# Local attention in shifted stages: TensorE's order, where a job's squares are taken, and one copy in place of four

**Trace summary.** The page is one execution under the profiler, slowest core; times in us unless marked ns, Lnnn a source line. Parts: engine busy times, 40 slices in busy tenths (PEclk is TensorE's granted clock), DMA queues, the critical chain, the costliest instruction groups (busy, mean ns, idle before and its releaser), DMA issues. The chain is left out here.

```text
span 6204.0 us, 161424 instructions
## 1 busy us (share of the span) xinstructions
PE 5057.0 (82%) x63808; PEld 2746.5 (44%) x63808; DVE 3565.5 (57%) x5172; ACT 3480.0 (56%) x10701; POOL 2018.9 (33%) x1438
## 2 busy tenths in 40 slices
PE   7888887777767888888888888888888888888887
PEld 3333333222224445545554455445545544554453
DVE  5677666333335556655666566555656565665564
ACT  3444444233225666666666666666666666666665
POOL 2122211000004444444444444344444444444441
PEclk9999998777678999999999999998999999999998
DMA  1000000000013233333333333333333333333332
GB/s 40 0 0 0 0 0 21 0 0 0 0 58 75 66 70 70 81 81 71 70 74 83 73 71 73 77 79 69 71 70 88 76 69 70 76 85 70 70 70 79
DMA packets 197293, 340.19 MB, mean 55 GB/s; under 512 B 63568, under 2 KB 63568, under 8 KB 195024
## 3 DMA queue, kind: packets, MB, share of 16 engines
q1 hardware_dynamic: 196560, 330.14, 22.5%
HBM read 34.19 MB, written 6.29 MB: 7 GB/s over the span
## 5 line engine op out<-in xcount | busy, mean ns | idle before, releaser
L376 ACT ACTIVATE c_Pb<-c_S,c_nb 128x64 f32<-128x64 f32 x3072 | 914.4, 323 | 477.9 <-DVE c_nb L665 476.4
L342 POOL TENSOR_TENSOR c_F<-c_tAB 128x1024 f32<-128x1024 f32 x384 | 905.9, 2359 | 8.8 <-DVE c_tAB L646 8.5
L646 DVE SCALAR_TENSOR_TENSOR c_tAB<-c_PA,c_WP,c_base 128x1024 f32<-128x1024 f32 x384 | 492.9, 1284 | 662.1 <-ACT c_sq L361 652.7
L330 POOL TENSOR_TENSOR c_Pb<-c_Pb,c_rs 128x512 f32<-128x512 f32 x384 | 400.0, 1042 | 1449.1 <-DVE c_rs L673 1449.1
L334 POOL TENSOR_TENSOR c_sq<-c_sq 128x512 f32<-128x512 f32 x384 | 486.6, 1267 | 1068.3 <-ACT c_sq L361 1068.3
L661 DVE COPY c_VO<-c_PB 128x512 f32<-128x512 f32 x384 | 265.2, 691 | 938.3 <-PE c_PB L479 938.3
L470 PE MATMUL c_PD<-c_sq,c 128*128 128x512 f32 x768 | 525.6, 773 | 332.7 <-DVE c_F L653 323.1
L376 ACT ACTIVATION_READ_ACCUMULATOR c_Pb<-c_S,c_nb 128x1 f32 x3072 | 665.9, 217 | 0.0
L519 PE MATMUL c_S<-c_PTs,c_VE 64*64 64x32 f32 x10752 | 442.8, 224 | 207.7 <-DVE c_PTs L679 198.9
L519 PEld LDWEIGHTS c_S<-c_PTs,c_VE 64*64 64x64 f32 x10752 | 404.8, 139 | 366.3 <-issue 366.3
L389 ACT ACTIVATE c_OT<-c_S 64x256 f32<-64x256 f32 x1536 | 542.8, 377 | 23.2 <-PE c_S L519 10.5
(11 more groups left out here) (247 smaller groups left out, 9515.2 us busy)
## 6 DMA issues: line engine op xcount, KB each, us to landing
c_QK<-c_F SPq DMA_DIRECT2D x3072, 64.0 KB, 2.0
c_VE<-c_VO SPq DMA_DIRECT2D x384, 128.0 KB, 2.6
c_VE<-c_VO SPq DMA_DIRECT2D x384, 96.0 KB
c_stage<-in_w_heads SPq DMA_DIRECT2D x24, 256.0 KB, 4.2
c_WT<-in_w_tails SPq DMA_DIRECT2D x6, 1024.0 KB, 5.9
a_W<-in_w_level SPq DMA_DIRECT2D x1, 3335.5 KB, 10.6
c_WT<-in_w_tails SPq DMA_DIRECT2D x6, 537.5 KB, 3.7
b_W<-in_w_level SPq DMA_DIRECT2D x1, 3133.0 KB, 10.2
```

Source lines behind the costliest of these rows:

```text
L330: nc.gpsimd.tensor_tensor(p, p, rs[:, n % 2, :].unsqueeze(2).broadcast_to([P, HS, KEYS]), ALU.mult).then_inc(*p_ready.up())
L342: nc.gpsimd.tensor_tensor(F[:, j % 2], tAB[:, j % 2, 0], tAB[:, j % 2, 1], ALU.add).then_inc(*rotated.up())
L376: e = nc.scalar.activation(Pb[:, n % 2, i, :], S[:, n % 2, r, c * KEYS:(c + 1) * KEYS], ACT.Exp, bias=nb[:, n % 2, r * PS + c:r * PS + c + ...
L646: nc.vector.scalar_tensor_tensor(out=tAB[:, kind, half], in0=bank[:, :].unsqueeze(1).broadcast_to([P, 2, SEQ]), scalar=WP[:, 2 * kind + ha ...
```

**Old kernel.**

| What | Value |
|---|---|
| Median of 3 runs | 6201.04 us (6194.84 to 6217.79) |
| Profiled execution, its span | 6205.79 us, 6204.0 us |
| Busy: TensorE, VectorE, ScalarE, GpSimd | 82%, 57%, 56%, 33% |
| Granted TensorE clock, 2400 to 3200 us | 0.93 |
| `sumsq` matmuls of a stage, line 470, at 4134.70 us | 1.12 us |
| `out_copy`, line 389, four in a stage | 377 ns each |
| `pt_copy`, line 679, at 4141.07 us | 0.68 us |

**Computes.**

```python
x = attn_layer(shift_tokens(x), Wqkv[i], q_scale[i], k_scale[i], Wo[i]) + x   # for i in range(6)
x = ffn_layer(shift_tokens(x), ln_g[i], ln_b[i], W1[i], b1[i], W2[i], b2[i]) + x

def attn_layer(x, Wqkv, qs, ksc, Wo):
    q, k, v = jnp.split(x @ Wqkv, 3, -1)             # 16 heads of 64
    q = l2norm(q) * qs
    k = l2norm(k) * ksc
    q = q * cos * scale + rotate_half(q) * sin * scale
    k = k * cos * inv + rotate_half(k) * sin * inv
    out = local_attention(q, k, v)                   # windows of 32 queries, 64 keys, softmax
    return out @ Wo

def ffn_layer(x, g, bln, W1, b1, W2, b2):
    mu = x.mean(-1, keepdims=True)
    var = ((x - mu) ** 2).mean(-1, keepdims=True)
    xn = (x - mu) / jnp.sqrt(var + 1e-05) * g + bln
    a, gate = jnp.split(xn @ W1 + b1, 2, -1)
    return a * jax.nn.gelu(gate, approximate=False) @ W2 + b2
```

**Change tried.** On TensorE a stage now has the order scores, value products, value projection, first half of the job's projection, sum of squares of the job before, second half, and last the transposes of this stage's own probabilities. The squares are taken one stage later, after the products instead of before them. VectorE takes the maxima first, finishes the job before with `finish`, and copies the transposed probabilities with `pt_copy` last. The value products write each window parity into a bank of its own, so that one instruction of ScalarE copies what four did. The variance of the normalisation moves from `PA` to a bank of `S`, and pieces of the feed-forward move by a stage or within one.

```diff
 
                 def step(n, now, nxt, prev, new, fresh):
                     jb, tb = job_before(n, now, nxt)
-                    v, tv = v_unit(n - 1, now, nxt) if n else (None, None)
-                    if n % 2 and tv:
+                    v, tv = v_unit(n, now, nxt)
+                    if v % 2 and tv:
                         shift_values(v // 4, v % 4 // 2, tv)
                     if tb:
                         permute(jb, tb)
@@ -343,8 +343,9 @@
 
                 def step(n, now, nxt, prev, new, fresh):
                     j, tj = job(n, now, nxt)
-                    if tj:
-                        add_squares(j, tj)
+                    jb, tb = job_before(n, now, nxt)
+                    if tb:
+                        add_squares(jb, tb)
                     if now:
                         normalise(n, now)
                     if tj:
@@ -355,7 +356,7 @@
             @block.scalar
             def _(act):
                 def square(j, half, turn):
-                    act.wait_ge(*projected.nth(2 * j + half + 1, turn))
+                    act.wait_ge(*prods.nth(2 * j + half + 1, turn))
                     if j or not turn.first:
                         act.wait_ge(*(added if half else summed).nth(j, turn))
                     nc.scalar.activation(sq[:, half], (PB if half else PA)[:, :], ACT.Square).then_inc(*squared.up())
@@ -383,12 +384,8 @@
                     if i == 0 and not turn.first:
 
                         act.wait_ge(*wo_done.nth(PS * side + PS - PAIRS, turn))
-                    for r in range(2):
-                        for e in range(2):
-                            rows = slice(64 * (r ^ e), 64 * (r ^ e) + 64)
-                            mm = nc.scalar.activation(OT[rows, PS * side:PS * side + PS, e, 2 * i:2 * i + 2, :],
-                                                      S[rows, n % 2, r, :].rearrange("p (c j s q) -> p c j s q", c=PS, j=2, s=2)[:, :, :, e, :], ACT.Copy)
-                    mm.then_inc(*po_copied.up())
+                    nc.scalar.activation(OT[:, PS * side:PS * side + PS, :, 2 * i:2 * i + 2, :].rearrange("p c e j q -> p e c (j q)"),
+                                         S[:, n % 2, :, 0:PS * KEYS].rearrange("p e (c k) -> p e c k", c=PS), ACT.Copy).then_inc(*po_copied.up())
 
                 def norm_squares(turn):
                     act.wait_ge(*cen_done.nth(1, turn))
@@ -396,7 +393,7 @@
 
                 def norm_root(turn):
                     act.wait_ge(*var_done.nth(1, turn))
-                    nc.scalar.activation(csq[:, :], PA[:, :], ACT.Ln, bias=col["eps5"]).then_inc(*lnv.up())
+                    nc.scalar.activation(csq[:, :], S[:, 1, 1, :], ACT.Ln, bias=col["eps5"]).then_inc(*lnv.up())
                     act.wait_ge(*lnv.nth(1, turn))
                     nc.scalar.activation(rstd[:, :], csq[:, :], ACT.Exp, scale=-0.5).then_inc(*rstd_ready.up())
 
@@ -412,27 +409,27 @@
                     nc.scalar.preload_act_table_set("natural_log_exp_and_others")
 
                 def step(n, now, nxt, prev, new, fresh):
-                    j, tj = job(n, now, nxt)
                     jb, tb = job_before(n, now, nxt)
                     m, tm = back(n, 1, now, prev)
-                    if prev and n == 3:
-                        norm_squares(prev)
-                    if prev and n in (4, 5):
-                        gate_copy({4: 0, 5: 2}[n], prev)
                     if tb:
-                        inverse_norm(jb, tb)
-                    if tj:
-                        square(j, 0, tj)
-                        square(j, 1, tj)
-                    if prev and n == 3:
-                        norm_root(prev)
+                        square(jb, 0, tb)
+                        square(jb, 1, tb)
                     if now:
                         exp(n, now)
-                    if prev and n == 4:
+                    if prev and n == 5:
                         gate_copy(1, prev)
                     if tm:
                         out_copy(m, tm)
+                    if tb:
+                        inverse_norm(jb, tb)
+                    if prev and n == 2:
+                        norm_squares(prev)
+                    if prev and n == 3:
+                        norm_root(prev)
+                    if prev and n == 4:
+                        gate_copy(0, prev)
                     if prev and n == 5:
+                        gate_copy(2, prev)
                         gates(prev)
 
                 nc.scalar.preload_act_table_set("natural_log_exp_and_others")
@@ -448,19 +445,20 @@
                     nc.tensor.matmul(bank[:, :], WL[:, w], xh[:, x], start=False, stop=False)
                     nc.tensor.matmul(bank[:, :], WH[:, w], xl[:, x], start=False, stop=True).then_inc(*projected.up())
 
-                def both(j, turn):
+                def first(j, turn):
                     if j == 0:
                         pe.wait_ge(*shifted.nth(2, turn))
                     if turn.seq == 0 and j % 2 == 0:
                         pe.wait_ge(*split.nth(j + 2, Turn(turn.layer, 0, 1)))
                     if j or not turn.first:
-                        pe.wait_ge(*prods.nth(2 * j, turn))
+                        pe.wait_ge(*squared.nth(2 * j - 1, turn))
                     proj(j, 0, turn, PA)
 
-                    if turn.first and 3 < j < 7:
-                        pe.wait_ge(*v_put.nth(j - 3, turn))
-                    elif not turn.first or j == 7:
-                        pe.wait_ge(*v_put.nth((j - 3) if j > 3 else (j + 5) - NS, turn))
+                def second(j, turn, v, tv):
+                    if tv:
+                        pe.wait_ge(*v_put.nth(v + 1, tv))
+                    elif j:
+                        pe.wait_ge(*squared.nth(2 * j, turn))
                     proj(j, 1, turn, PB)
 
                 def sumsq(j, turn):
@@ -469,8 +467,12 @@
                         pe.wait_ge(*finished.nth(j, turn))
                     nc.tensor.matmul(PD[:, :], ones_head, sq[:, 0], start=True, stop=True).then_inc(*summed.up())
 
-                def v_proj(v, turn):
+                def v_proj(v, turn, j, tj):
                     side, i = divmod(v, TILES)
+                    if tj:
+                        pe.wait_ge(*squared.nth(2 * j, tj))
+                    elif v == 5:
+                        pe.wait_ge(*squared.nth(2 * JOBS, turn))
                     if turn.seq == 0 and i == 0:
                         pe.wait_ge(wv_in[side].sem, turn.layer * 16 + 16)
                     at = turn.seq * (SEQ + 1) + i * TILE
@@ -516,7 +518,7 @@
                             v, k = window(4 * i + b)
                             for r in range(2):
                                 rows, out = slice(64 * r, 64 * r + 64), 64 * (r ^ b % 2)
-                                mm = nc.tensor.matmul(S[out:out + 64, n % 2, r, c * TILE + WIN * b:c * TILE + WIN * b + WIN],
+                                mm = nc.tensor.matmul(S[out:out + 64, n % 2, b % 2, c * KEYS + WIN * (b // 2):c * KEYS + WIN * (b // 2) + WIN],
                                                       v[rows, side, k, c * DH:(c + 1) * DH], PTs[rows, c, WIN * b:WIN * b + WIN], start=True, stop=True)
                     mm.then_inc(*pv_done.up())
 
@@ -535,9 +537,11 @@
                     pe.wait_ge(*x1_ready.nth(2, turn))
                     nc.tensor.matmul(PC[:, :], const.cen, x1s[:, 0:SEQ], start=True, stop=True).then_inc(*cen_done.up())
 
-                def variance(turn):
+                def variance(turn, now):
+                    if now:
+                        pe.wait_ge(*exps.nth(4, now))
                     pe.wait_ge(*csq_ready.nth(1, turn))
-                    nc.tensor.matmul(PA[:, :], ones_mean, csq[:, :], start=True, stop=True).then_inc(*var_done.up())
+                    nc.tensor.matmul(S[:, 1, 1, :], ones_mean, csq[:, :], start=True, stop=True).then_inc(*var_done.up())
 
                 def gate(c, turn):
                     f, m = FCH[c]
@@ -565,61 +569,51 @@
 
                 def step(n, now, nxt, prev, new, fresh):
                     j, tj = job(n, now, nxt)
+                    jb, tb = job_before(n, now, nxt)
                     v, tv = v_unit(n, now, nxt)
                     m, tm = back(n, 1, now, prev)
-                    if tj:
-                        both(j, tj)
                     if now:
                         scores(n, now)
                     if tm:
-                        turn_probs(m, tm)
+                        if prev and n == 4:
+                            pe.wait_ge(*lnv.nth(1, prev))
+                        values(m, tm)
+                    if tv:
+                        v_proj(v, tv, j, tj)
                     if prev:
-                        if n == 0:
-                            out_proj(0, prev)
-                        if n == 1:
-                            out_proj(3, prev)
-                        if n == 2:
-                            out_proj(6, prev)
```

(78 more changed lines are left out.)

**Predicted.** TensorE's instruction order was taken as the bound: eight 8.4 us stages (67 us) plus single-stage parts make an 80 us turn against 89, 430 us less over 48 turns; with some kept back, 5840 us, between 5690 and 6050.

**After the run.** New time over old: 0.9087, so faster.

The kernel after the change takes 5643.9 us (median of 4 runs, 5632.92 to 5658.38) against 6209.41 us (4 runs, 6194.84 to 6232.8) before: a ratio of 0.9087, 95% interval 0.905 to 0.9125, 565 us less.

The account below looks back on a forecast made before the run.

Parts of the forecast that it names:

- the copy of the values waiting for a projection that stood late on TensorE: VectorE idles 544 us of 2500 before copying the values, its projection standing behind the sum of squares and the previous job's finish.
- The sum of the prediction: Eight plain stages, 67 us, plus parts of some stages give an 80 us turn against 89; 430 us less in 48 turns.
- stages at the lower clock level: Some of the 430 us gain was kept back for stages in which TensorE runs at its lower clock level.
- The plain stage: From one start of the value products to the next, TensorE and VectorE work in series was summed to 8.4 us.
- handing over: Some 0.4 us added to each plain stage for passing work between engines.
- parts of single stages: Ahead of the first projection: output projections 2.2 us, feed-forward matmuls 0.9, GELU with table loads some 4, VectorE's hidden work some 4.
- GELU and table loads: Feed-forward work that only some stages have, put at some 4 us on the path in front of the first projection.
- The two output projections: On TensorE ahead of the first projection: two take 1.1 us, and four were counted at 2.2 us.
- The rival: Serial chain from scores to copying meets lower-clock TensorE: stage near 12 us, 6400 us in all; slower given chance 0.08.

**Why the forecast had the direction right, the mechanism in part, and the size too small.**

**The main cause.** Two waits went out of the loop that runs through VectorE's products. The products of a job no longer wait for ScalarE's squares of the same projection, since the squares with their sum are taken a stage later; and TensorE does the value projection early, no longer behind the sum of squares and its wait for VectorE's finish. VectorE's idle time ahead of the first product and of the copy of the values fell from 4.15 to 2.20 us of a stage. With the squares put back in front of the products, the kernel took 6025.15 us instead of 5643.9, 381 us more, and the wait ahead of the first product went from 0.98 to 2.50 us of every stage, ended by the square. Of that, 0.51 us of a stage is the square's own wait for the sum of squares of the job before, which only this kernel has; at most 196 us are owed to it, so the squares' place is worth an estimated 185 to 381 us. From the other side, the old kernel with just the value projection moved ahead of the sum of squares took 5984.38 us against 6224.28, 240 us less. The two overlap, so their microseconds don't add, and which of them is the larger is not settled.

**What the forecast had seen of it.** It named the copy of the values waiting for a projection that stood late on TensorE, 544 us of 2500, and that wait did fall by half. It did not name the wait of the first product for ScalarE's square, 1.73 us of every old stage, though its sum for a new stage silently leaves it out. So the mechanism was right for one of the two waits, and the other came along with the change that the forecast described.

**The clock rose instead of taking some back.** The sum of the prediction came to 80 us for a turn and 430 us in all, which is 5771 us; the forecast then held back 70 us of that for stages at the lower clock level. This step failed, though not alone: the sum without it is still 127 us too long. Between 3000 and 5400 us the granted clock went from 0.92 to 0.96. Of the pairs of matmuls for the sum of squares, 69 of 214 ran at the lower level before and 3 of 223 after; with only the value projection moved into the wait ahead of them it was 22 of 213, at 0.94. So waits that the change removed had been making the work behind them slow. But the clock is not the main cause: with the squares put back in front of the products it stays at 0.96, and that kernel is only 194 us faster than the one before.

**The plain stage was summed 0.6 us too long.** This is the term that missed by most: 230 us over 384 stages. It was put at 8.4 us; the trace shows 7.80 from copy to copy in one stage, and the five stages behind the first of a turn, with their extra parts, average 7.99. By the starts, it is 3.03 us from the copy of the transposed probabilities to the copy of the values, 0.87 from there to the first product (the two together forecast at 3.7), 1.56 to the second (forecast 1.8), 1.21 to the finish and 1.13 to the next copy (forecast 1.28 and 1.21). The forecast then added 0.4 us for handing over, which the starts hold already; that is the larger part of the miss. Over eight stages the 0.6 us are 4.8 us; with the parts of single stages, below, a turn came to 77 us instead of 80.

**The parts of single stages were summed 1.6 us too short.** The prediction put 13 us of a turn on them, and they took 14.6 (76.95 less eight times 7.80), which by chance hid 77 of the 230 us. The stage behind the GELU holds 6.7 of the 14.6 us, where some 4 were allowed for GELU and table loads and 0.9 for a matmul; the two stages behind it hold 3.6 and 3.4, the other five 0.9 together. The two output projections ahead of the first projection show as a wait: between 2600 and 5400 us the first product waited 1.04 us for its projection in the second stage of a turn, and 0.05 to 0.17 us in the three stages behind it.

**The rival did not come.** The fear was that scores, exponentials, normalising, transposing and copying in one stage would form a chain with TensorE at the lower level, near 12 us a stage. Its condition was missing: the granted clock was 0.96, and 3 of 223 pairs ran at the lower level. The chain itself costs little: TensorE waited 101.2 us for normalised probabilities in all 384 stages, 0.26 us of each. How close a stage can come to such a length shows when another link is late: with the sum of squares moved behind the transposes, and nothing else, a stage took 13.6 us, at a granted clock of 0.86, and the kernel 7132 us. After the change that sum stands between the two projections, beside VectorE's first product.

**What the average hid.** The prediction set a plain new stage against the old average of 11.2 us. Old stages 0 and 1 took 9.5 and 9.7 us and old stage 2 took 14.8; of the 12.1 us gained in a turn some 7 lie in stage 2 alone, as far as the stages of the two kernels can be set side by side. ScalarE's 6.4 us wait for the centring matmul in it was the most striking row of that stage, and moving other work past it gave 23 us in all. By the trace, TensorE reached that matmul late because residual, finish, sum of squares and value projection followed one another, the last two at the lower clock level (granted clock 0.50 from 4156 to 4160 us).

**What stays open.** Having the transposes in their own stage is worth 135 us (5778.63 us with them a stage later), but whether by the shorter wait of the second product or by the clock, 0.94 against 0.96, was not separated. The order of finish and transposed copy on VectorE was not varied. The squares were not put in front of the products with a second `sq` to write to, which would tell their place from their wait for the sum of squares. Products and squares of one bank side by side, which would split it further, were not tried; the Trainium skill, page "PSUM — Partial Sum Buffer", section "PSUM bank collisions raise a hardware error", says that two engines must not access one bank in the same partitions at once, reads included, and no run here shows it.

**What to carry to other kernels.**

Where two engines need the same result, let the one that is on the loop take it first and give the other one, whose result is wanted a step later, the next stage: here putting it back cost 381 us, of which at most 196 are owed to a buffer that then came free late. If you put such an order back to measure it, look for waits that the old kernel didn't have. Fill TensorE's wait with work that is ready, and count what stands behind the wait as cheaper too, since it may come back to the higher clock. And don't take the longest wait of a trace for the cause; ask whether what it waits for is itself late.

**What the runs showed that was not expected.**

Some VectorE instructions that touch SBUF alone became much slower, with nothing changed in them: the subtraction for the low part of the inputs took 0.69 us before and 1.64 us on average after (line 634 before, line 628 after), and the addition of the norm's offset 486 and 1174 ns; the rounding of the inputs ahead of the subtraction took 927 and 1100 ns. Before, no GpSimd instruction runs beside the subtraction (GpSimd's lines end at 4138.20 and begin again at 4140.02):

```profile
4138.52 0.69 DVE L634 TENSOR_TENSOR c_xl<-xf,c_xh 128x512 fp32r<-128x512 f32 x1
```

```profile
4135.83 2.37 POOL L342 TENSOR_TENSOR c_F<-c_tAB 128x1024 f32<-128x1024 f32 x1
4140.02 1.27 POOL L334 TENSOR_TENSOR c_sq<-c_sq 128x512 f32<-128x512 f32 x1 [1.82 <-ACT c_sq L361]
```

After, the subtraction starts inside GpSimd's addition of the squares, which runs from 4058.63 to 4060.10 us, and ends 0.55 us behind it:

```profile
4059.00 1.65 DVE L628 TENSOR_TENSOR c_xl<-xf,c_xh 128x512 fp32r<-128x512 f32 x1
```

```profile
4058.63 1.47 POOL L334 TENSOR_TENSOR c_sq<-c_sq 128x512 f32<-128x512 f32 x1
```

The row fits a VectorE that stood still until GpSimd had ended, but for 0.14 us: 0.55 us are left behind that end, and alone it takes 0.69. The Trainium skill, page "SBUF — State Buffer", section "SBUF: two separate sides", says that the port pair VectorE and GpSimd share is locked for a whole instruction and that the loser blocks; these rows agree to that 0.14 us. The longer times are 0.95 us of a turn in the subtraction, which stands in stage 0, and 0.69 us in the norm's offset; no run here takes the overlap away.
